# Later spreading of B and C over the partitions, and gates spread by TensorE, in a decoder layer

**Profiler page.** One profiled execution on the slowest core, in us unless ns is written; L12 is line 12 of the kernel. 1 busy time (PEld: TensorE's weight loads), 2 busy tenths in 40 slices (PEclk: granted clock), 3 DMA queues, 4 the chain that ended last, 5 costly groups with the idle time before them and its releaser, 6 DMA issues.

```text
span 116.7 us, 3755 instructions; the slowest of 8 cores (112.5 to 116.7 us)
## 1 busy us (share of the span) xinstructions
PE 98.6 (84%) x1538; PEld 73.6 (63%) x1538; DVE 66.6 (57%) x148; ACT 68.2 (58%) x165; POOL 35.2 (30%) x41
## 2 busy tenths in 40 slices
PE   5968979999996789999989879787879999989500
PEld 2427548876675559867678657454379899858300
DVE  3000186699758974982799567885345000098871
ACT  4066899694995846577799785454783597000000
POOL 4100654200200599586724994502000000000000
PEclk9999999999999967999999999999999999999995
DMA  2889999500789980000000002979400052500001
GB/s 72 192 272 269 279 314 317 200 15 0 147 92 298 399 153 6 6 0 6 6 0 6 6 0 71 338 213 360 155 6 0 6 99 52 152 0 0 0 0 45
DMA packets 9338, 13.28 MB, mean 114 GB/s; under 512 B 881, under 2 KB 6889, under 8 KB 9321
## 3 DMA queue, kind: packets, MB, share of 16 engines
q1 hardware_dynamic: 9321, 13.05, 39.4%
HBM read 12.45 MB, written 0.60 MB: 112 GB/s over the span
## 4 chain that ended last, share of the span: by engine, by line
PE 54%; DVE 16%; DMA 14%; issue 6%; ACT 4%; SPq 1%; POOLq 1%; DVEq 1%; POOL 0%; ACTq 0%
PE bank L802 8%; DVE two L1618 7%; DMA early<-in_ctx 6%; DMA scr_g<-hst_all 6%; PE bank L813 5%; PE bank L1047 5%; PE bank L942 4%; PE bank L954 4%; PE bank L928 4%; PE bank L778 4%; PE bank L787 4%; PE bank L887 3%; DMA early<-scr_g 3%; PE bank L960 2%; PE bank L898 2%
## 5 line engine op out<-in xcount | busy, mean ns | idle before, releaser
L555 POOL TENSOR_TENSOR hst_all<-du,bc_b 128x1024 f32<-128x1024 f32 x7 | 17.4, 2502 | 8.2 <-DVE du L1393 8.2
L1175 ACT ACTIVATE bank<-delta,neg_a 128x256 f32<-128x256 f32 x32 | 14.2, 470 | 2.0 <-DVE delta L1387 0.7
L1413 DVE TENSOR_TENSOR_SCAN bank<-bank,hst_all 128x256 f32<-128x256 f32 x18 | 11.4, 680 | 3.7 <-ACT bank L1175 3.3
L787 PE MATMUL bank<-zeros 128*128 128x512 bf16 x36 | 10.9, 434 | 1.2 <-DVE zeros L1622 1.2
L1047 PE MATMUL bank<-v_silu,w 128*128 128x128 f32 (+1 forms) x100 | 11.7, 277 | 0.0
L1047 PEld LDWEIGHTS bank<-v_silu,w 128*128 128x128 f32 (+1 forms) x100 | 11.3, 191 | 0.2 <-issue 0.2
L813 PEld LDWEIGHTS bank<-mv,steps 64*32 64x32 f32 x496 | 6.1, 108 | 5.9 <-issue 4.9
L1136 ACT ACTIVATE ln_r<-ln_mv,const 128x1 f32<-128x1 f32 x2 | 0.6, 295 | 15.5 <-DVEq L1375 15.5
L813 PE MATMUL bank<-mv,steps 64*32 64x16 f32 x496 | 8.0, 184 | 1.5 <-issue 1.5
L778 PE MATMUL bank<-hc,const 128*128 128x256 f32 x26 | 8.5, 415 | 0.5 <-DVE hc L1424 0.5
L1413 DVE TENSOR_TENSOR_SCAN hst_all<-bank,hst_all 128x256 f32<-128x256 f32 x14 | 8.8, 668 | 0.2 <-ACT bank L1175 0.2
(11 more groups left out here) (169 smaller groups left out, 196.1 us busy)
## 6 DMA issues: line engine op xcount, KB each, us to landing
w<-in_w SPq DMA_DIRECT2D x2, 1152.0 KB, 12.1
bc_b<-scr_b SPq DMA_DIRECT2D x4, 512.0 KB, 9.7
w<-in_w SPq DMA_DIRECT2D x1, 1664.0 KB, 10.6
w<-in_w SPq DMA_DIRECT2D x1, 1536.0 KB, 14.8
bc_c<-scr_c SPq DMA_DIRECT2D x4, 256.0 KB, 9.6
w<-in_w SPq DMA_DIRECT2D x1, 864.0 KB, 15.1
early<-in_xk SPq DMA_DIRECT2D x2, 264.0 KB, 3.4
late<-in_late SPq DMA_DIRECT2D x1, 528.0 KB, 7.5
```

What stands on the lines that cost most here:

```text
L555: return engine.tensor_tensor(h, du[:, :, :].unsqueeze(1).broadcast_to([P, NS, 2, L]), bc_b[:, NS * i:NS * i + NS, :].unsqueeze(2).broadca ...
L787: pe.matmul(bank[IDLE_BANK][:, 0:IDLE_N], zeros[:, 0:P], zeros[:, :], start=True, stop=True)
L1175: act.activation(o[:, L * e:L * e + L], delta[:, e, :], ACT.Exp, scale=neg_a[:, e, k:k + 1]).then_inc(s_decay, 1)
L1413: dve.tensor_tensor_scan(h if k in POOL_C else o, o, h, 0.0, ALU.mult, ALU.add).then_inc(s_scan, 1)
```

**Starting point.**

- median of 3 runs: 119.29 us (118.9 to 120.95)
- profiled execution: its time, its span: 118.5 us, 116.7 us on core 1
- spans of the 8 cores: 112.5 to 116.7 us
- TensorE busy, VectorE, ScalarE, GpSimd: 84%, 57%, 58%, 30% of the span
- chain that ended last, by engine: TensorE 54%, VectorE 16%, DMA 14%, issue 6%, ScalarE 4%
- in the chain: DMA scr_g<-hst_all, DMA early<-scr_g: 6%, 3% of the span
- bc_b<-scr_b, bc_c<-scr_c: 4 transfers of 512 KB and 4 of 256 KB, 9.7 and 9.6 us to landing (median)

**Task.**

```python
x = _layernorm(x + attn(x))              # delta rule, 16 heads of 16
# cross part: a state-space scan over ctx, gated by silu(x)
def step(state, xs):                     # xs over the 256 positions; 16 states of 256 channels
    d_t, B_t, C_t, u_t = xs
    dA = jnp.exp(d_t[..., None] * A)
    state = state * dA + (d_t * u_t)[..., None] * B_t[:, None, :]
    y_t = jnp.einsum('ben,bn->be', state, C_t)
    return (state, y_t)
x = _layernorm(x + y * silu(z))
# mixture of experts: 2 shared, 16 routed, 4 chosen for a token, 176 hidden units each
scores = sigmoid(flat @ centroids.T) + bias
vals, idx = jax.lax.top_k(scores, 4)
gating = gating / clip(gating.sum(-1), 1e-08)
hj = relu(flat @ w1 + b1); yj = hj @ w2 + b2
acc = acc + yj * g[:, None]              # for every routed expert
x = _layernorm(x + shared + acc)
```

**Patch.** The third and fourth quarter of B and C are issued only once GpSimd has formed the inputs of pair 1 and pair 3. The gates no longer go through DRAM: seven matmuls with a constant 0/1 matrix `sel` (18 rows, an own small load) spread them into two PSUM banks, and `gated_tails` reads the gates there; its second part waits for its own bank, its first only for the hidden tiles it multiplies. The pairs on TensorE come in rising order. The function `work` names the same in the plan.

```diff
+BC_AFTER = {2: 1, 3: 3}
...
+            sp.dma_start(sel[TAIL_AT:TAIL_AT + NX, :], sel_d).then_inc(s_sel, 16)
...
             def spread_rows(j):
                 sp.wait_ge(s_kept, 32)
                 n = BCS * j
+                if j in BC_AFTER:
+                    sp.wait_ge(s_dbu, sum(x <= BC_AFTER[j] for x in POOL_DBU))
                 sp.dma_start(bc_b[:, n:n + BCS, :], scr_b[n:n + BCS, :].partition_broadcast(P)).then_inc(s_bc_b[j], 16)
                 sp.dma_start(bc_c[:, n:n + BCS, :], scr_c[n:n + BCS, :].partition_broadcast(P)).then_inc(s_bc_c[j], 16)
-
-            def keep_gates():
-                sp.wait_ge(s_gT, 1)
-                sp.dma_start(scr_g.rearrange("(e r) t -> e r t", e=NX), hT[TAIL_AT:TAIL_AT + NX, FT - 1, :].unsqueeze(1).broadcast_to([NX, TAIL, OWN])).then_inc(s_kept_g, 16)
-
-            def spread_gates():
-                sp.wait_ge(s_kept_g, 16)
-                whole = NX * TAIL // P
-                sp.dma_start(spread[:, 0:whole, :], scr_g[0:P * whole, :].rearrange("(f p) t -> p f t", p=P)).then_inc(s_spread, 16)
-                sp.dma_start(spread[0:TAIL_AT, whole, :], scr_g[P * whole:NX * TAIL, :]).then_inc(s_spread, 16)
...
+            def spread_gates(g):
+
+                o = fill(f"s{g}")
+                pe.wait_ge(s_gT, 1)
+                pe.wait_ge(s_sel, 16)
+                r = slice(TAIL_AT, TAIL_AT + NX)
+                for i in range(min(4, NTT - 4 * g)):
+                    at, n = P * (4 * g + i), min(P, NX * TAIL - P * (4 * g + i))
+                    mm = pe.matmul(o[0:n, OWN * i:OWN * i + OWN], sel[r, at:at + n], hT[r, FT - 1, :], start=True, stop=True)
+                filled(f"s{g}", mm)
...
             def gated_tails(g):
 
-                if g == 0:
-                    dve.wait_ge(s_spread, 32)
+                o = take(f"s{g}")[:, :].rearrange("p (f t) -> p f t", t=OWN)
                 first, last = NX + 4 * g, min(FT, NX + 4 * g + 4)
                 dve.wait_ge(s_hT, last)
                 whole = min(last, F // P)
-                dve.tensor_tensor(hT[:, first:whole, :], hT[:, first:whole, :], spread[:, first - NX:whole - NX, :], ALU.mult).then_inc(s_tail, whole - first)
+                dve.tensor_tensor(hT[:, first:whole, :], hT[:, first:whole, :], o[:, 0:whole - first, :], ALU.mult).then_inc(s_tail, whole - first)
                 if whole < last:
                     h = hT[0:TAIL_AT, whole, :]
-                    dve.tensor_tensor(h, h, spread[0:TAIL_AT, whole - NX, :], ALU.mult).then_inc(s_tail, 1)
+                    dve.tensor_tensor(h, h, o[0:TAIL_AT, whole - first, :], ALU.mult).then_inc(s_tail, 1)
+                dve.wait_ge(s_tail, last - NX)
+                free(f"s{g}")
```

More of the change, by code:

```diff
@@ L148 @@
     ("pe", "hid", 1): 83.723, ("pe", "hid", 2): 85.583, ("pe", "gT", 0): 87.443, ("pe", "hid", 3): 87.843, ("pe", "hid", 4): 89.703,
[2 rows of a table removed]
-    ("pe", "rest", 0): 100.848, ("pool", "eye", 0): 6.9, ("pool", "conv", 0): 11.25, ("pool", "tile_k", 0): 14.75,
[2 rows of a table added]
+    ("pe", "rest", 0): 100.848, ("pe", "spread", 0): 89.7, ("pe", "spread", 1): 89.71, ("pool", "eye", 0): 6.9, ("pool", "conv", 0): 11.25, ("pool", "tile_k", 0): 14.75,
     ("pool", "conv", 1): 15.75, ("pool", "ud", 0): 19.9, ("pool", "vv", 0): 28.55, ("pool", "dbu", 1): 38.1, ("pool", "dbu", 2): 40.5,
@@ L157 @@
     ("pool", "ln", 1): 75.073, ("sp", "rows", 0): 22.75, ("sp", "bc", 0): 24.55, ("sp", "bc", 1): 25.45, ("sp", "bc", 2): 26.35,
-    ("sp", "bc", 3): 27.25, ("sp", "weights", 0): 65.343, ("sp", "gates", 0): 88.343, ("sp", "spread", 0): 91.343,
+    ("sp", "bc", 3): 27.25, ("sp", "weights", 0): 65.343,
     ("sp", "give", 0): 107.398,
@@ L303, in work @@
     bcs = []
[L304 to L309, removed]
     dt = op("pe", "dt", 0, 1.1, [dtlo], takes=["dt"], ins=4)
@@ L320, in work @@
         on_pool = i in POOL_DBU
+        j = NS * i // BCS
+        if j == len(bcs):
+            bc = op("sp", "bc", j, 0.9, [kept, ("sp", "bc", j - 1) if j else None, dbu.get(BC_AFTER.get(j))])
+            bcs.append(op("load", "bc", j, 2.8, [bc], lag=1.5))
         dbu[i] = op("pool" if on_pool else "dve", "dbu", i, 2.4 if on_pool else 1.25, [du, bcs[NS * i // BCS], scan.get(NS * (i - NH) + 1), *[add.get(NS * (i - NH) + n) for n in range(NS) if NS * (i - NH) + n in POOL_C], dbu.get(i - 1)])
@@ L337, in work @@
                                      takes=["ysum"] * (k == 0), ins=2)
+    weights = op("sp", "weights", 0, 1.5, [*bcs, ("act", "mv12", 0)])
+    w2 = [op("load", "w2", 0, 6.0, [weights], lag=2.0)]
+    w2.append(op("load", "w2", 1, 6.0, [w2[0]], lag=2.0))
     silu = op("act", "silu", 0, 1.3, [decay, norms])
@@ L362, in work @@
         relu.append(op("act", "hid", g, .315 * n, [hid[g], z, *relu[-1:]], frees=[f"h{g}"]))
-    g_kept = op("sp", "gates", 0, .4, [gT], lag=2.6)
-    spread = op("sp", "spread", 0, .8, [g_kept], lag=3.2)
+    spread = []
     for g in range(2):
-        tails.append(op("dve", "tails", g, .75, [spread, relu[-1], *tails[-1:]]))
+        spread.append(op("pe", "spread", g, .49 if g == 0 else .37, [gT, *spread[-1:]], takes=[f"s{g}"], ins=4 - g))
+        tails.append(op("dve", "tails", g, .65, [spread[g], relu[min(NFG - 1, (NX + 4 * g + 3) // 4)], *tails[-1:]], frees=[f"s{g}"]))
     for j in range(NPAIR):
         p = op("pe", "m", j, .87, [relu[(NSH + 2 * j + 1) // 4], hid[-1], w2[(NSH + 2 * j + 1) // W2_PARTS]], takes=[f"m{j}"], ins=4)
-        pairs.append(op("dve", "m", j, .9, [p, gates, acc, *pairs[-1:]], frees=[f"m{j}"]))
+        pairs.append(op("dve", "m", j, 1.13, [p, gates, acc, *pairs[-1:]], frees=[f"m{j}"]))
     p = op("pe", "rest", 0, 4.1, [*tails, gT, p, w2[1]], takes=["out"], ins=18)
@@ L380, with decoder_layer @@
 PLAN = work()
-def decoder_layer(nc, xk_d, ctx_d, const_d, wq_d, wv_d, heads_d, xproj_d, dtproj_d, late_d, router_d, b1_d, w1_d, w2_d, out_d):
+def decoder_layer(nc, xk_d, ctx_d, const_d, wq_d, wv_d, heads_d, xproj_d, dtproj_d, late_d, router_d, sel_d, b1_d, w1_d, w2_d, out_d):
     turns, order = PLAN.turns, PLAN.order
@@ L386, in decoder_layer @@
     scr_c = nc.dram_tensor("scr_c", (DS, OWN), F32).ap()
-    scr_g = nc.dram_tensor("scr_g", (NX * TAIL, OWN), F32).ap()
     with ExitStack() as ctx:
@@ L414, in decoder_layer @@
         b1 = sb("b1", [P, FT])
-        spread = early[:, 0:NTT * OWN].rearrange("p (f t) -> p f t", f=NTT)
+        sel = sb("sel", [P, NX * TAIL])
         ud = sb("ud", [P, 2, OWN])
@@ L546, in decoder_layer @@
         s_score, s_gate, s_gT, s_tail, s_hT, s_acc, s_last = (sem(f"s_{n}") for n in ("score", "gate", "gT", "tail", "hT", "acc", "last"))
-        s_half, s_kept_g, s_xe, s_tap, s_spread, s_ud, s_mine = sem("s_half"), sem("s_kept_g"), sem("s_xe"), sem("s_tap"), sem("s_spread"), sem("s_ud"), sem("s_mine")
+        s_half, s_xe, s_tap, s_sel, s_ud, s_mine = sem("s_half"), sem("s_xe"), sem("s_tap"), sem("s_sel"), sem("s_ud"), sem("s_mine")
         s_tile_g, s_bd, s_low, s_blank, s_pair = sem("s_tile_g"), sem("s_bd"), sem("s_low"), sem("s_blank"), sem("s_pair")
@@ L631, in _ @@
                     load_weights()
[L632 to L635, removed]
                 elif name == "give":
@@ L1097, in _ @@
                     gate_columns()
+                elif name == "spread":
+                    spread_gates(which)
                 elif name == "hid":
@@ L1737 @@
         "router": beside(lmask, np.tile(v["L0_ffn_bias"], (P, 1))),
+        "sel": (np.arange(NX)[:, None] == np.arange(NX * TAIL)[None, :] // TAIL).astype(np.float32),
         "b1": b1.reshape(FT, P).T,
@@ L1742 @@
     shared = {k: np.ascontiguousarray(a) for k, a in shared.items()}
-    names = ("xk", "ctx", "const", "wq", "wv", "heads", "xproj", "dtproj", "late", "router", "b1", "w1", "w2")
+    names = ("xk", "ctx", "const", "wq", "wv", "heads", "xproj", "dtproj", "late", "router", "sel", "b1", "w1", "w2")
     in_maps = []
```

**Predicted.** At the end VectorE, waiting for the gates' DRAM round trip, was taken as the bound, not TensorE; after the change both would meet near 110 us. Sum: 119.3 - 1.8 (end) - 1.4 (middle) = 116.1 us, range 114.3 to 118.0.

**After the run.** The edit cost 4.4% of the run time.

The changed kernel took 125.15 us (median of 4 runs, 124.02 to 126.5), the kernel before 119.67 us beside it: a ratio of 1.044, interval 1.030 to 1.058. It is slower. The profiled execution took 124.02 us; its slowest core was core 2.

A forecast was written before the change was run, and what follows sets the result against it.

The forecast's parts named there:

- At the end of the kernel, 1.8 us less: Kernel end: removing the gates' DRAM round trip, with seven spreading matmuls added, gives back 1.8 us, up to 2.6.
- the delay of the hidden tiles: Kernel end: seven spreading matmuls ahead of the last hidden tiles cost at most 1.6 us; last ReLU ends near 100.4 us.
- In the middle, 1.4 us less on the slowest core: Behind the burst of all four quarters: lowered clock loses 1.6 us on the slowest core; later quarters win back 1.4 us.
- The way to the other side: After 42 us: third quarter's burst among TensorE's small steps holds up an engine, lowers the clock, costs 2.5 us: 120 us.

**Why the prediction was wrong.**

Forecast were 116.1 us, 114.3 to 118.0; measured were 125.15 us. The main cause of the loss is the fourth quarter of B and C, sent later: with it alone sent later the kernel took 124.61 us (123.69 to 124.98), with all four sent together and the gates still spread by TensorE 119.33 us (117.39 to 120.48), on the same chip. The transfer of 768 KB kept the DMA engines busy for 6 to 8 us on four of eight cores, until 55 to 57 us. In that time TensorE ran through a stretch of many small instructions, and its next block of them arrived only with the last packets of the burst: 8.4 to 9.9 us after the one before, where some 4 us is usual. On these four cores TensorE stopped for 1.6 to 3.8 us in the middle of a step, where the program has no wait, went on 2.2 to 2.5 us behind the block's packet, and was granted half its clock from then until 68 to 73 us. On the other four cores the same burst was over by 53 us, the block came at 50.9 to 52.4 us, and TensorE stopped near 57 us for 0.6 us, at full clock.

What that costs can be read from two cores of one execution of the changed kernel, 3 (full clock here) and 6. At the start of the first matmul of L944, a group of the delta rule, core 6 is 2.0 us behind (39.32 against 37.30 us), at the router's scores 8.6 us (91.14 against 82.53 us). Of the 6.6 us between, 1.5 us is the longer stop (2.14 against 0.61 us); the rest, some 5 us, goes with the half clock. The 2.0 us came earlier, with the clock at 0.50 in 20 to 25 us, which core 7 of the kernel before shows as well, so it isn't the change's.

The Trainium skill, "Runtime: NRT & Kernel Launch", section "Instruction fetch mechanics", says that an engine refills its instructions in 16 KiB blocks over a DMA queue of its own and that this is mostly hidden. The trace agrees on the blocks (12 packets, 0.20 MB, about 17 KB each). It wasn't hidden in the changed kernel, and here the measurement decides: 2.14 us on core 2, 3.79 us on core 4.

Point by point:

- **At the end of the kernel, 1.8 us less.** The mechanism was right, the size off by half. The round trip through DRAM is gone, but on a core at full clock the stretch from turning the gates over to the last instruction is 22.83 us before and 21.95 us with the gates by TensorE, 0.9 us less. The term that was too small is the delay of the hidden tiles: priced at 1.6 us, it measured 2.3 us (from turning the gates over to ScalarE's last group 8.3 us, and 5.9 before). The 14 took 1.93 us, and the hidden groups between them 1.98 us each, where three in a row had taken 5.45 us.
- **In the middle, 1.4 us less on the slowest core, from sending two quarters of B and C later.** This step failed: instead of 1.4 us less it was some 5.3 us more (119.33 to 124.61 us). I took the load of the early burst as the cost and its later part as free, since GpSimd had time for it. GpSimd had: it never waited for the late quarter. And the early loss did go: in the changed kernel no core was at half clock between 26 and 57 us, where core 1 of before was from 42 to 46 us. But the burst's other victim, TensorE's instructions, wasn't priced at its new place. The trace of before had the sign, a stop of 0.94 us at 40.29 us on core 1 that nothing explained, with half clock soon behind it; with the burst moved the stop was two to four times as long.
- **The way to the other side**, a later burst among TensorE's small steps that lowers the clock, was the right one, but named for the third quarter and priced at 2.5 us, which would have left 120 us. It was the fourth quarter, and some 5.3 us. Slower by over 2% had 4 chances in 100.
- **Where the early burst stays**, with the gates alone changed, the kernel took 119.33 us against 119.24, so the 0.9 us of the end doesn't show in the slowest of eight cores. There two cores stopped at 45 us for 1.7 and 2.0 us behind the early burst, with 4 to 7 us of half clock, and they were the slowest: the early burst costs in the same way. With only the 256 KB of C rows of the fourth quarter late the kernel took 118.08 us (on another chip, beside 121.65 us for the kernel before), with no half clock behind that transfer. So not any transfer at that point costs; one of three times the bytes does.

Not settled: why the same transfer lasted 3.5 to 5 us on four cores and 6 to 8 us on the others of one execution; what it is in a burst that holds the block up, as one core still stopped for 3.72 us with the 768 KB sent in four pieces; and why copies of the same bytes to a place that nobody reads, beside the early ones, cost only 1.5 us (120.79 against 119.33 us) although four of eight cores stopped.

**What to carry to other kernels.**

A transfer that no engine waits for can still stop one. Before a large transfer is moved, look at what TensorE runs at its new place: where it lives on many small instructions and their blocks come every 4 us or so, a long transfer holds the next block up. Here one that was over in 3.5 to 5 us cost TensorE 0.6 us, one of 6 to 8 us cost 1.6 to 3.8 us and some ten us of half clock behind it. Cutting its bytes to a third helped (118.08 us); cutting it into pieces that wait for each other didn't (124.75 us). Sending it where the instructions are few and long is a way that no run here tried. Idle time ahead of an instruction in the middle of a group that has no wait there is the mark to look for, and the granted clock of the stretch behind it tells what it costs in all.

**What the runs showed of the hardware.**

- Blocks of instructions stand in the profile as packets of a DMA queue beside the data (q8, 12 packets). They came some 4 us apart on TensorE's small steps, 5.8 to 6.5 us apart around a burst of 3.5 to 5 us, and 8.4 to 9.9 us apart around one of 6 to 8 us.
- After each of 16 stops of 1.6 to 4.1 us in these kernels TensorE went on 2.2 to 2.6 us behind the packet of its block.
- The load of the experts' weights can do it too: with only the C rows late, one core stopped for 4.07 us at 70.45 us, and the block came in the middle of that load.
- Of 18 stops of 1.3 to 3.8 us that began between 54 and 61 us, 17 were followed by 6 to 14 us at half clock; one of 2.21 us wasn't. Stops of up to 1.04 us there kept the full clock, but one of 0.94 us at 40.29 us in the kernel before had half clock behind it.
- A burst can hold the DMA engines and move little: on core 2 a share of 0.71 at 39 GB/s in 50 to 52 us, 1.19 at 232 GB/s in the next two.
- A 128x128 matmul over 18 rows (2 instructions) takes 0.27 us in a group of four (1.08 us), no less than one over 128 rows (0.25 us in a group of eight, 1.98 us).
